# Deformable product in two wide steps, fewer transfers, and a third ScalarE slot in a four-layer image kernel

## The diff under test

The deformable product is taken in two steps of 512 pixels and one column half, in place of four steps of two 128-pixel tiles on two column halves. The parts of q and k go to DRAM already in stacked order in five transfers, and come back in two (layer 2); layer 0's come back in six for twelve. The negated maxima of layer 2 become one product, one copy and one transfer. `o` shrinks to one bank, since the two halves of the queries are now the outer loop and the keys the inner one; the bank goes to a third slot of the small ring, and the probabilities get a third buffer. Waits that another wait covers are dropped or merged. The product with the values has its own places in TensorE's table, all places are new, and the first and last four images get shifts of their own.

```diff
-STAT_PARTS = (0, 0, 1, 1, 0, 2)
-MOV_PARTS = (0, 1, 0, 1, 2, 0)
+RUNS = ((0, 0, 3), (3, 1, 2), (5, 2, 1))
+STACK0_DMAS, SPREAD2_DMAS, STACK2_DMAS = 6, 5, 2
+E_SLOTS, P_SLOTS = 3, 3
...
-            s += [(n * ROUND + place, name, n, *args) for n in range(IMAGES)]
+            s += [(n * ROUND + place + EDGE.get(n, {}).get(engine, {}).get(name, 0), name, n, *args)
+                  for n in range(IMAGES)]
...
+def latest(eng, sem, *values):
+
+    wait(eng, sem, max(values))
...
-        p0 = sb("p0", [P, 2, HALF])
+        p0 = sb("p0", [P, P_SLOTS, HALF])
-        p2 = sb("p2", [P, 2, HEADS, HALF])
+        p2 = sb("p2", [P, P_SLOTS, HEADS, HALF])
-        ering = [ctx.enter_context(nc.psum_tensor(f"ering{i}", [P, HALF], F32)) for i in range(2)]
-        o = ctx.enter_context(nc.psum_tensor("o", [P, PX], F32))
+        ering = [ctx.enter_context(nc.psum_tensor(f"ering{i}", [P, HALF], F32)) for i in range(E_SLOTS)]
+        o = ctx.enter_context(nc.psum_tensor("o", [P, HALF], F32))
...
+            def spread2(n):
+                sp.wait_ge(split2, SPLITS * n + SPLITS)
+                wait(sp, stacks2_in, STACK2_DMAS * 16 * (n - 1))
+                to, top = parts2_d[n % 2], parts2[:, 0:1, :].broadcast_to([P, 2, PX])
+                for rows, at, src in ((slice(0, P), 0, parts2[:, 0:2, :]),
+                                      (slice(0, C), 2, parts2[0:C, 1:3, :]), (slice(0, C), 4, top[0:C]),
+                                      (slice(C, P), 2, top[C:P]), (slice(C, P), 4, parts2[C:P, 1:3, :])):
+                    sp.dma_start(to[rows, at:at + 2, :], src).then_inc(parts2_out, 16)
...
-                for b in range(PARTS):
-                    for stack, part, at in ((mov2, MOV_PARTS[b], 0), (stat2, STAT_PARTS[b], C)):
-                        src = parts2_d[n % 2, part, at:at + C, :].rearrange("(h d) n -> d h n", h=HEADS)
-                        sp.dma_start(stack[D * b:D * b + D, n % 2, :, :], src).then_inc(stacks2_in, 16)
+                for stack, at in ((mov2, 0), (stat2, C)):
+                    src = parts2_d[n % 2, at:at + C, :, :].rearrange("(h d) p n -> (d p) h n", h=HEADS)
+                    sp.dma_start(stack[0:ROWS, n % 2, :, :], src).then_inc(stacks2_in, 16)
...
             def max2(n, h, t):
                 slot = take("max2", n, h, t)
-                wait(dve, neg2_done, NEGS * n)
+                if h == 0 and t == 0:
+                    wait(dve, neg2_done, NEGS * n)
...
-            def e_slot(name, *args, use=0):
-                wait(pe, e_read, e.count(name, *args, use=use) - 2)
+            def e_slot(name, *args, use=0, read=()):
+                latest(pe, e_read, e.count(name, *args, use=use) - E_SLOTS, *read)
                 return ering[e.slot(name, *args, use=use)]
...
             def deform(n, m):
                 slot = e_slot("deform", n, m)
-                for odd in range(2):
-                    px = W + (2 * m + odd) * P
-                    mm(slot[odd * C:(odd + 1) * C, 0:P], identf[:, C:P], xp[:, n % 2, px:px + P], True, False)
-                pe.wait_ge(e_read, e.count("turn", n, 2 * m + 1, use=1))
+                to, at = slot[C:P, :], W + m * HALF
+                mm(to, identf[:, C:P], xp[:, n % 2, at:at + HALF], True, False)
+                pe.wait_ge(e_read, e.count("turn", n, 4 * m + 3, use=1))
                 for q in range(5):
-                    for odd in range(2):
-                        last = mm(slot[odd * C:(odd + 1) * C, 0:P], wd[:, q, :],
-                                  ts[:, (2 * m + odd) % 4, q * P:(q + 1) * P], False, q == 4)
+                    last = mm(to, wd[:, q, :], ts[:, :, q * P:(q + 1) * P], False, q == 4)
                 last.then_inc(e_full, 1)
...
             def pv2(n, w):
-                pe.wait_ge(e_read, e.count("exp2", n, w, HEADS - 1))
-                if w == 0:
-                    pe.wait_ge(e_read, e.count("v2", n))
-                    wait(pe, o_read, attends.count("pv2_end", n) - 1)
-                t, b = w // 2, w % 2
+                b, t = w // TILES, w % TILES
+                latest(pe, e_read, e.count("exp2", n, w, HEADS - 1), *([e.count("v2", n)] if t == 0 else ()))
+                if t == 0:
+                    wait(pe, o_read, attends.count("pv2", n, w) - 1)
                 for h in range(HEADS):
-                    last = mm(o[32 * h:32 * h + 32, b * HALF:(b + 1) * HALF], va[:, n % 2, t, 32 * h:32 * h + 32],
-                              p2[:, w % 2, h, :], t == 0, t == TILES - 1)
+                    last = mm(o[32 * h:32 * h + 32, :], va[:, n % 2, t, 32 * h:32 * h + 32], p2[:, w % P_SLOTS, h, :],
+                              t == 0, t == TILES - 1)
                 last.then_inc(pv2_done, 1)
...
             def exp2(n, w, h):
                 slot = take("exp2", n, w, h)
-                wait(act, pv2_done, 16 * n + w - 1)
-                act.activation(p2[:, w % 2, h, :], slot[:], ACT.Exp).then_inc(e_read, 1)
...
+                freed = 16 * n + w - P_SLOTS
+                if h == 0 and freed >= 0 and turns[("pv2", *divmod(freed, 16))] > turns[("exp2", n, w, 0)]:
+                    act.wait_ge(pv2_done, freed + 1)
+                act.activation(p2[:, w % P_SLOTS, h, :], slot[:], ACT.Exp).then_inc(e_read, 1)
```

More of the change, by code:

```diff
@@ L36 @@
 HALF = PX // 2
+WINDOWS = 2 * TILES
 D = 16
@@ L72 @@
 }
-ROUND = 1000
+ROUND = 1000000
 PLACE = {
     "SP": {
[L78 to L85, removed]
+        "load": (4151505,),
+        "spread0": (4330273,),
+        "in0": (4662131,),
+        "stacks0": (4550025,),
+        "map": (5253184,),
+        "spread2": (6766537,),
+        "stacks2": (6890678,),
+        "rows2": (7983136,),
+        "store": (10191714,),
@@ L114 @@
[L114 to L121, removed]
[10 rows of a table removed]
[L132 to L136, removed]
+        "qk0": (5351524,),
+        "max0": (5737369, 5741867, 5748234, 5753937, 5771627, 5799448, 5823030, 5849943),
@@ new lines @@
+        "v0": (5818340,),
+        "mrow0": (5917844, 5918017),
+        "exp0": (5945380, 5945636, 5946669, 5969379, 5979209, 6025236, 6037352, 6077705, 6078262, 6089329, 6100828,
+            6105600, 6116312, 6117917, 6120758, 6125016),
+        "pv0": (5948664, 5951793, 6015461, 6024227, 6026608, 6072993, 6088991, 6089720, 6106730, 6117267, 6117759,
+            6129953, 6138936, 6140711, 6152590, 6158366),
+        "out0": (6203894,),
+        "back0": (6250121,),
+        "conv": (6300176,),
@@ L137 @@
+        "offsets": (6376853,),
+        "turn": (6716691, 6802378, 6857141, 6951434, 7173668, 7262332, 7483798, 7496251),
+        "deform": (6981443, 7533612),
+        "stat": (7607307,),
[14 rows of a table added]
+        "sums": (9946572,),
+        "back2": (10008265,),
+        "proj": (10406371,),
+        "x2t": (10776825,),
+        "sigma": (10930388,),
     },
     "ACT": {
[L139 to L148, removed]
[8 rows of a table removed]
[L157 to L160, removed]
+        "high0": (5311016,),
+        "v0": (5868027,),
+        "mrow0": (6010950, 6014056),
+        "exp0": (6043766, 6047442, 6047795, 6079654, 6087298, 6147458, 6147870, 6152585, 6153535, 6165445, 6183986,
+            6184042, 6184522, 6188012, 6188975, 6190846),
@@ L169, in order, with __init__ @@
         for args, place in zip(product(*(range(k) for k in ARGS.get(name, ()))), places):
-            s += [(n * ROUND + place, name, n, *args) for n in range(IMAGES)]
+            s += [(n * ROUND + place + EDGE.get(n, {}).get(engine, {}).get(name, 0), name, n, *args)
+                  for n in range(IMAGES)]
     return sorted(s)
 class Ring:
-    def __init__(self, uses, slots):
+    def __init__(self, uses, slots, first=lambda *_: True):
         self.slots, self.numbers = slots, {}
         for _, name, *args in order("PE"):
-            for use in range(uses.get(name, 0)):
+            for use in range(uses.get(name, 0) if first(args[-1]) else 0):
                 self.numbers[(name, *args, use)] = len(self.numbers)
@@ L342, in build @@
             (gamma, "gamma"), (wproj, "wproj"), (vecs, "vecs"), (mask, "mask"), (wd, "wd"))
-        d, e = Ring(D_STEPS, 2), Ring(E_STEPS, 2)
-        attends = Ring({"pv0_end": 1, "pv2_end": 1}, 1)
+        d, e = Ring(D_STEPS, 2), Ring(E_STEPS, E_SLOTS)
+        attends = Ring({"pv0": 1, "pv2": 1}, 1, lambda w: w % TILES == 0)
         D_ALL = len(d.numbers)
+        turns = {tuple(step): k for k, (_, *step) in enumerate(order("PE"))}
         def run(engine, steps):
@@ L395, in spread0 @@
                 sp.wait_ge(split0, SPLITS * n + SPLITS)
-                wait(sp, stacks0_in, 2 * PARTS * 16 * (n - 1))
+                wait(sp, stacks0_in, STACK0_DMAS * 16 * (n - 1))
                 for b in range(2):
@@ L403, in stacks0 @@
                 if n:
-                    sp.wait_ge(e_full, e.count("exp0", n - 1, TILES - 1, 1))
-                for b in range(PARTS):
```

(133 more changed lines are left out.)

212 lines of the change are left out of this document (150 added, 62 removed), and 75 rows, old and new, of tables (EDGE, PLACE).

## The computation

```python
# layer 0
attn = softmax(einsum('bci,bcj->bij', q, k), axis=1);  x = x + gamma * einsum('bci,bij->bcj', v, attn)
# layer 1: offsets from two 3x3 convolutions, then four corners gathered for each of nine taps
sampled = sum over 4 corners of gather(y, x) * weight          # (n, 9, h, w, c)
out = einsum('nkhwc,ock->nohw', sampled, w_deform);  x = relu(batchnorm(out) + x)
# layer 2
h = groupnorm(x); q, k, v = split(w_qkv @ h);  attn = softmax(q k / 4)   # 4 heads of 16 channels
x = x + w_proj @ (attn v)
# layer 3
x = whiten(x) over all 32 images, in groups of 16 channels (5 Newton steps)
```

## Baseline

| what | before |
|---|---|
| time, median of 3 | 4016.3 us (4010.37 to 4026.02) |
| the profiled execution, its time and its span | 4020.14 us, 4018.3 us |
| TensorE (PE) busy, matmuls | 3412.9 us (85%), 19368 instructions |
| VectorE (DVE) busy | 3239.6 us (81%) |
| GpSimd (POOL) busy | 2547.1 us (63%) |
| ScalarE (ACT) busy | 2192.3 us (55%) |
| chain that ended last | PE 37%, DVE 18%, POOL 15%, issue 13%, DMA 9%, ACT 8% |
| granted TensorE clock, mean | 0.947 of full speed |

### Profiler output for the unedited kernel

One profiled execution on the slowest core, in us unless ns is written; L12 is line 12 of the kernel. 1 busy time (PEld: TensorE's weight loads), 2 busy tenths in 40 slices (PEclk: granted clock), 3 DMA queues, 4 the chain that ended last, 5 costly groups with the idle time before them and its releaser, 6 DMA issues.

```text
span 4018.3 us, 57775 instructions
## 1 busy us (share of the span) xinstructions
PE 3412.9 (85%) x19368; PEld 1472.0 (37%) x19368; DVE 3239.6 (81%) x4331; ACT 2192.3 (55%) x4065; POOL 2547.1 (63%) x2308
## 2 busy tenths in 40 slices
PE   4556988998989989989889899889898899897885
PEld 1233333443333334434333344443333444442222
DVE  4468888888888988888889888888898888887623
ACT  1222655555666555555666655555666555565460
POOL 0777767676766676667666766677666767776000
PEclk9767999999999999999999999999999999998898
DMA  1345434554555445545554445454544455554204
GB/s 27 106 122 126 117 110 115 125 124 122 127 127 125 106 116 121 123 120 130 124 125 109 120 117 126 119 130 123 125 111 118 115 124 125 122 127 118 38 6 170
DMA packets 263397, 460.32 MB, mean 115 GB/s; under 512 B 124596, under 2 KB 131776, under 8 KB 263104
## 3 DMA queue, kind: packets, MB, share of 16 engines
q0 software_dynamic: 110592, 302.14, 27.2%
q1 hardware_dynamic: 137408, 120.95, 15.9%
q10 hardware_dynamic: 15104, 33.56, 2.4%
HBM read 390.74 MB, written 65.15 MB: 113 GB/s over the span
## 4 chain that ended last, share of the span: by engine, by line
PE 37%; DVE 18%; POOL 15%; issue 13%; DMA 9%; ACT 8%; SPq 0%; DVEq 0%; ACTq 0%
POOL G L463 15%; PE o L805 13%; PE dring L805 10%; PE ering L805 10%; DMA G<-table_d,idx 8%; DVE mx L672 6%; DVE gs L603 4%; ACT p L1148 2%; ACT xp L1098 2%; PE ering L868 1%; PE ering L898 1%; DVE gs L606 1%; DVE bnst L621 1%; ACT xr L1098 1%; ACT ha L1130 1%
## 5 line engine op out<-in xcount | busy, mean ns | idle before, releaser
L463 POOL DMA_INDIRECT G<-table_d,idx x2304 | 2546.9, 1105 | 1179.7 <-issue 677.4
L1148 ACT ACTIVATE p<-ering 128x512 f32<-128x512 f32 x2048 | 1131.2, 594 | 455.1 <-PE ering L805 441.8
L672 DVE TENSOR_REDUCE mx<-dring 128x1 f32<-128x1024 f32 x1024 | 1230.4, 1217 | 121.2 <-PE dring L805 110.7
L805 PE MATMUL dring<-stat,mov 96*128 96x512 bf16 x2560 | 793.9, 403 | 237.5 <-DVE mx L672 163.7
L603 DVE TENSOR_TENSOR gs<-G,wt 128x768 f32<-128x768 f32 x768 | 709.4, 948 | 335.9 <-DMA G<-table_d,idx 310.7
L805 PE MATMUL ering<-mov,stat 98*128 98x512 bf16 x2560 | 909.3, 392 | 76.0 <-ACT p L1148 27.2
L805 PEld LDWEIGHTS ering<-mov,stat 98*128 98x128 bf16 x2560 | 221.8, 97 | 946.0 <-ACT p L1148 659.9
L805 PE MATMUL o<-p,va 128*32 128x512 f32 x4096 | 553.9, 611 | 0.0
L805 PE MATMUL o<-p,v 128*128 128x512 f32 x1024 | 549.2, 618 | 0.3 <-ACT p L1064 0.3
L1064 ACT ACTIVATE p<-ering 128x512 f32<-128x512 f32 x512 | 305.7, 597 | 356.7 <-PE ering L805 354.5
L805 PEld LDWEIGHTS dring<-stat,mov 96*128 96x128 bf16 x2560 | 242.0, 103 | 610.0 <-DVE mx L672 241.7
(11 more groups left out here) (166 smaller groups left out, 2621.2 us busy)
## 6 DMA issues: line engine op xcount, KB each, us to landing
G<-table_d,idx POOLq DMA_INDIRECT x2304
parts_d<-parts ACTq DMA_DIRECT2D x32, 768.0 KB, 3.9
mov<-parts_d SPq DMA_DIRECT2D x192, 128.0 KB
stat<-parts_d SPq DMA_DIRECT2D x192, 128.0 KB
table_d<-xt SPq DMA_DIRECT2D x256, 64.0 KB
xin<-in_x SPq DMA_DIRECT2D x32, 256.0 KB
xint<-in_xt SPq DMA_DIRECT2D x32, 256.0 KB
x_d<-x SPq DMA_DIRECT2D x64, 128.0 KB, 6.6
```

The lines of the kernel that those rows point to most:

```text
L463: pool.indirect_dma_start(G[:, t % 2, CORNERS * C * k:CORNERS * C * (k + 1)], None, table_d[n % 2], bass.IndirectOffsetOnAxis(idx[:, n % 2 ...
L672: dve.tensor_reduce(mx2[:, h, t:t + 1], slot[:], AX.X, ALU.max).then_inc(d_read, 1)
L805: return pe.matmul(to, lhsT, rhs, start=start, stop=stop)
L1148: act.activation(p2[:, w % 2, h, :], slot[:], ACT.Exp).then_inc(e_read, 1)
```

## A guess before measuring

No engine is saturated; a chain of waits through TensorE, VectorE, GpSimd and ScalarE bounds the 112.9 us period. 4.3 − 8 = −3.7 us an image, times 32 = −118 us from 4016, about 3900 us, range 3770 to 4070.

## Timing with the edit

Change in run time: +3.7%.

The changed kernel takes 4168.33 us (median of 8 runs, 4160.37 to 4176.67) against 4017.34 us before: a ratio of 1.0373, 95% interval 1.0357 to 1.0388. It is 3.7% slower, where 2.9% faster was forecast.

What follows compares the result with a forecast made beforehand.

Steps and rivals of the forecast that it cites:

- No engine is saturated, so order costs as much as work does: Steady period: waits pass through TensorE, VectorE, GpSimd and ScalarE in turn, so order and short buffers cost like work; unpriced.
- The deformable product, 138 us more over 32 images: On TensorE, two groups of 5.2 us replace four of 1.49 us: 4.3 us more an image, 138 us over 32.
- The third slot, "8 us of the 19.3": TensorE's weight loads wait 19.3 us an image for ScalarE's exponentials; third slot and probability buffer recover about 8 us.
- Fewer transfers and dropped waits, counted as nothing: Transfers are off the path with most of a period to land; dropped waits save issue time; counted as nothing.
- The other side, "4154 us": Rival: order already hides slot waits, longer deformable product stays on TensorE whole: 4016 + 138 = 4154 us; slower 0.28.

## Review

### Why the prediction was wrong

The main cause of the loss is the new order of the steps on the engines, a part of the change to which the prediction gave no price. With every other part of the change kept and the places of the old order put back, the kernel took 3962.0 us, 1.5% less than the kernel before; with the new places it took 4168.3 us. So the new places cost 206 us, and all the rest together gains 59, half of the 118 us forecast.

- **No engine is saturated, so order costs as much as work does: right, and not followed.** The prediction said this, and the sum that came after it priced work and slots only. The new order was taken as neutral although every place in it was new. That is the step that failed.
- **What the new order does.** It puts steps that wait for each other next to each other. VectorE waited 10.0 us an image for the products whose maxima it takes (2.5 before, 3.1 with all parts in the old order): a 5.3 us deformable product ran on TensorE ahead of the product that VectorE needed next, and the long waits behind it, two an image, make some 73 of 84 us. TensorE in turn waited 3.4 us an image for the negated maxima that VectorE makes for the exponentials, and for the work behind that gap the granted clock was half of full speed: 116 us of 1000 at the lower clock, 41 before, 62 with all parts in the old order. From one image to the next the new order takes 7.2 us more than the old one with the same parts: 3.5 us more of TensorE standing idle and 3.6 us more of its being busy, about what the lower clock costs (an estimate: half of 7.0 us an image more at it). With the wait for the negated maxima taken out the kernel took 4099.6 us, so this wait and the clock behind it account for about 69 of the 206 us. Making layer 2's negated maxima earlier in VectorE's order gave nothing (4166.6 us): TensorE waited 3.6 us for layer 0's instead.
- **The deformable product, 138 us more over 32 images: size right, price wrong.** Its work grew as forecast: 10.6 us an image for 6.0 by the timeline (two groups of 5.3 us), where 4.3 us more was forecast. But the kernel before with only that product made wider (and one ScalarE copy of its result for two) took 3954.2 us, about 70 us less than the runs of the kernel before beside it. TensorE had 11.5 us of idle time an image; with the longer product it had 6.2, and never fell to the lower clock in 1000 steady microseconds. In the new order, the product put back to pairs of narrow instructions took 74 us off; of 5.6 us of TensorE work taken out of an image, 3.4 turned into idle time. The wider product cost 74 us in one order and nothing in the other. The Trainium skill's "TensorE: Matmul & The Clock Gate", section "Part 3: Packing small matmuls — row/col tiling", advises to run small products side by side on tiles of the array; the trace agrees that this is quicker by itself (24 narrow instructions in 1.49 us, 12 of twice the columns in 2.73 us), and the runs show that in the kernel before the time did not follow. Why the idle time fell there, by the product or by its copy, is open.
- **The third slot, "8 us of the 19.3": one row fell, the time did not.** The 19.3 us an image (19.8 when the 1000 us are counted as 8.7 images) were waits of TensorE's weight loads for ScalarE to free a slot. In the changed kernel they were 12.4: 7.4 us less, almost the estimate. But the waits of weight loads that name no releaser rose by 10.5 us, and the period, the time from one image to the next, grew from 114.4 to 119.8 us. A weight load can wait while earlier products still run, and then its wait is not time of the period: in the kernel before, TensorE's products themselves stood only 1.0 us an image for the same exponentials (25.6 us in 3000), so there was little for a slot to win. With all parts in the old order, letting the exponentials run a step further ahead cut the weight loads' wait (128.8 to 100.7 us of 1000), raised that of the products (6.7 to 59.2 us of 3000 on the small ring), and cost 50 us (4011.8 us). Taking the weight loads' wait for time of the period was the second wrong step.
- **Fewer transfers and dropped waits, counted as nothing: consistent.** All parts in the old order (3962.0 us) and the wide product alone (3954.2 us) differ by 8 us, in ratios to the kernel before of 0.9848 and 0.9823 with overlapping intervals. The transfers, the one bank, the third slot and the dropped waits together add nothing that shows. They were not run one by one, so gains and losses among them could cancel.
- **The other side, "4154 us", came within 15 us of the measured time for a wrong reason.** It priced the longer product staying on TensorE whole. That product without the new order made the kernel before faster, so the agreement is chance.

Open: which engine's new places make the other two thirds of the 206 us. The waits point to the maximum products between TensorE and VectorE and to GpSimd's later indices, but no run isolates them. The worth of the third slot within the new order is not known either; that order needs three slots.

### What to carry to other kernels

When a kernel's engines each run a fixed order and none is saturated, a change that also reorders is two changes: run the new parts in the old order first. A wait that a trace shows at a weight load is not yet a gain to be had; look first at how long the products themselves stand idle for the same cause. And more work on the busiest engine can be free where that engine stands idle in the middle of each period, as 5 us an image more on TensorE were here in the old order.

### What the runs showed of the hardware

In the changed kernel TensorE stood idle for 2.67 us, waiting for VectorE's negated maxima, and behind that gap the granted clock was 0.50 for some 6 us. The other place of the same image had two shorter gaps close together, 0.63 and 1.97 us (2032.6 to 2036.0 us), and 0.50 from about 2035 to 2042 us. The kernel before shows the same behind one gap an image, here in its windows (stretch; its us; busy us and instructions of PE, PEld, DVE, ACT, POOL; granted clock; DMA share; GB/s):

```profile
2108.00:2110.00 2.00, 0.36 (x2) 0.16 (x3) 2.00 (x3) 0.00 (x0) 1.70 (x2) 0.94 0.30 88
2110.00:2112.00 2.00, 2.00 (x8) 1.28 (x7) 1.85 (x2) 0.53 (x1) 1.47 (x2) 0.50 0.42 123
```

There TensorE had stood 2.93 us before it started again at 2109.64. That a longer product in the old order took away every such stretch, 41 us of 1000 to none, was not foreseen. Nor was it that less time at the lower clock can go with a longer run: with all parts in the old order it was 62 us of 1000 in a run of 3962.0 us, and with the exponentials a step further ahead 24 us in one of 4011.8.
